# Expert biases of a mixture-of-experts FFN: added by VectorE from an fp32 copy on every partition, in place of a TensorE product

## The edit

The biases are held in fp32 on all 128 partitions. Two DMAs broadcast them from DRAM once the last product of the cross attention is done. The matmul against the ones goes, and with it the ones, the split into parts, GpSimd's memset of the bias tile and the four DMAs into it. VectorE adds the bias in two new instructions per tile, from PSUM into two new SBUF tiles, hsum (128x512) and ysum (128x256), which ScalarE reads in place of PSUM. For that VectorE also reads the tile's expert number into a register.

```diff
@@ -500,6 +495,9 @@
             weights(7)
             sp.dma_start(out[B * T:B * T + P, :], pad[:, 0:D]).then_inc(padded, 16)
             sp.dma_start(slot_in[E * CAP:ROWS, :], pad[:]).then_inc(padded, 16)
+            sp.wait_ge(x_filled, x_item(B - 1, X_O))
+            sp.dma_start(bias[:, 0:E * H], eb1.partition_broadcast(P)).then_inc(bias_in, 16)
+            sp.dma_start(bias[:, E * H:], eb2.partition_broadcast(P)).then_inc(bias_in, 16)
             store_x2(B - 1)
 
             sp.wait_ge(pads_s, 1)
...
@@ -884,14 +882,14 @@
 
             def hidden(i, e, slot):
                 pe.wait_ge(xT_lo, done(i))
-                pe.wait_ge(sil_s, done(i - 2))
+                pe.wait_ge(hsum_s, done(i - 2))
                 o = psum[:, 2 + slot, :]
                 for k in range(KD):
                     for n, (a, w) in enumerate(PAIRS):
-                        mm(o, xT[:, slot, a, k * P:(k + 1) * P],
+                        last = mm(o, xT[:, slot, a, k * P:(k + 1) * P],
                            w12[:, bass.ds(e, 1), 0, w, k * H:(k + 1) * H].rearrange("p a f -> p (a f)"),
-                           k == 0 and n == 0, False)
-                mm(o, ones2[:], bias[:, bass.ds(e * H, H)], False, True).then_inc(l1_f, 1)
+                           k == 0 and n == 0, k == KD - 1 and n == 2)
+                last.then_inc(l1_f, 1)
 
             def turn_hidden(i, slot):
                 pe.wait_ge(sil_s, done(i))
...
@@ -903,14 +901,14 @@
 
             def output(i, e, slot):
                 pe.wait_ge(hT_lo, done(i))
-                pe.wait_ge(y_s, done(i - 2))
+                pe.wait_ge(ysum_s, done(i - 2))
                 o = psum[:, 6 + slot, 0:D]
                 for k in range(KH):
                     for n, (a, w) in enumerate(PAIRS):
-                        mm(o, hT[:, slot, a, k * P:(k + 1) * P],
+                        last = mm(o, hT[:, slot, a, k * P:(k + 1) * P],
                            w12[:, bass.ds(e, 1), 1, w, k * D:(k + 1) * D].rearrange("p a f -> p (a f)"),
-                           k == 0 and n == 0, False)
-                mm(o, ones2[:], bias[:, bass.ds(e * D + E * H, D)], False, True).then_inc(l2_f, 1)
+                           k == 0 and n == 0, k == KH - 1 and n == 2)
+                last.then_inc(l2_f, 1)
 
             experts = {}
 
...
@@ -1254,11 +1251,6 @@
             dve.sem_inc(z_by_dve, z_all["dve"])
             V.memset(mhalf[:], -0.5)
             V.memset(eps4[:], 4 * EPS)
-            V.memset(ones1[:], 0.0).then_inc(ones_s, 1)
-            dve.wait_ge(ones_s, 1)
-            V.memset(ones1[0:2, :], 1.0).then_inc(ones_s, 1)
-            dve.wait_ge(ones_s, 2)
-            V.tensor_copy(ones2[:], ones1[:])
             V.memset(ones1b[:], 1.0)
             V.memset(onesb[:], 1.0).then_inc(setup, 1)
             def low_const(n, w, raw):
...
@@ -1323,11 +1315,6 @@
             low_const(C_O, w_o[:], o_raw)
             dve.drain().then_inc(x_by_dve, 1)
             r_y(0)
-            dve.wait_ge(ld["ffn"], 2 * 16)
-            V.tensor_copy(b_parts[:, 0, :], b_raw[:]).then_inc(b_parts_s, 1)
-            dve.wait_ge(b_parts_s, 1)
-            V.tensor_tensor(b_parts[:, 1, :], b_raw[:], b_parts[:, 0, :].bitcast(f32), ALU.subtract
-                            ).then_inc(b_parts_s, 1)
             turn(1, True, True, False)
             with dve.Fori(2, B - 1) as i:
                 turn(i, True, True, True)
...
@@ -1408,6 +1395,23 @@
                 V.tensor_tensor(w_tile[:, bass.ds(i, 1)], w_part[:, slot, 0:1], w_part[:, slot, 1:2], ALU.add
                                 ).then_inc(picked, 1)
 
+            experts = {}
+
+            def expert(i):
+                return dve.value_load(tab[0:1, 0, bass.ds(i, 1)], min_val=0, max_val=E - 1)
+
+            def add_hidden(i, e, slot):
+                dve.wait_ge(l1_f, done(i))
+                dve.wait_ge(sil_s, done(i - 2))
+                V.tensor_tensor(hsum[:, slot, :], psum[:, 2 + slot, :], bias[:, bass.ds(e * H, H)], ALU.add
+                                ).then_inc(hsum_s, 1)
+
+            def add_out(i, e, slot):
+                dve.wait_ge(l2_f, done(i))
+                dve.wait_ge(y_s, done(i - 2))
+                V.tensor_tensor(ysum[:, slot, :], psum[:, 6 + slot, 0:D], bias[:, bass.ds(e * D + E * H, D)], ALU.add
+                                ).then_inc(ysum_s, 1)
+
             def number(i, place):
 
                 dve.wait_ge(freed, i + 1)
...
@@ -1415,15 +1419,23 @@
 
             def step(i, half, k, rows=True, out=True, turned=True):
                 slot = k % 2
+                if k == 0:
+                    experts[k] = expert(i)
+                if out:
+                    add_out(i - 3, experts[k - 3] if k > 2 else expert(i - 3), 1 - slot)
                 if rows:
                     low_rows(i + 1, 1 - slot)
                     pick_weight(i + 1, half + slot, 1 - slot)
+                add_hidden(i, experts[k], slot)
+                if k < 3:
+                    experts[k + 1] = expert(i + 1)
                 if out:
                     number(i - 3, (k + 1) % 4)
                 if turned:
                     low_hidden(i - 1, 1 - slot)
 
             dve.wait_ge(tab_s, 2)
+            dve.wait_ge(bias_in, 2 * 16)
             low_rows(0, 0)
             pick_weight(0, 0, 0)
             step(0, 0, 0, out=False, turned=False)
...
@@ -1436,8 +1448,11 @@
             for k in range(3):
                 step(FT - 4 + k, FT // 2 - 2 + k // 2, k)
             step(FT - 1, FT // 2 - 1, 3, rows=False)
+            add_out(FT - 3, expert(FT - 3), 1)
             low_hidden(FT - 1, 1)
             for i in range(FT - 3, FT):
+                if i > FT - 3:
+                    add_out(i, expert(i), i % 2)
                 number(i, i % 4)
 
 
...
@@ -1664,9 +1679,9 @@
                 A.activation(xT[:, slot, 0, :], psum[:, slot, 0:KD * P], ACT.Copy).then_inc(xT_hi, 1)
 
             def silu(i, slot):
-                act.wait_ge(l1_f, done(i))
+                act.wait_ge(hsum_s, done(i))
                 act.wait_ge(hT_f, done(i - 2))
-                A.activation(hid[:, slot, :], psum[:, 2 + slot, :], ACT.Silu).then_inc(sil_s, 1)
+                A.activation(hid[:, slot, :], hsum[:, slot, :], ACT.Silu).then_inc(sil_s, 1)
 
             def high_hidden(i, slot):
                 act.wait_ge(hT_f, done(i))
...
@@ -1674,10 +1689,10 @@
                 A.activation(hT[:, slot, 0, :], psum[:, 4 + slot, :], ACT.Copy).then_inc(hT_hi, 1)
 
             def weigh(i, place):
-                act.wait_ge(l2_f, done(i))
+                act.wait_ge(ysum_s, done(i))
                 act.wait_ge(freed, i + 1)
                 act.wait_ge(picked, i + 1)
-                A.activation(yo[:, place, :], psum[:, 6 + place % 2, 0:D], ACT.Copy, scale=w_tile[:, bass.ds(i, 1)]
+                A.activation(yo[:, place, :], ysum[:, place % 2, :], ACT.Copy, scale=w_tile[:, bass.ds(i, 1)]
                              ).then_inc(y_s, 1)
 
             def step(i, half, k, rows=True, out=True, turned=True):
...
@@ -1770,13 +1785,6 @@
                 turn(i, True, True, True)
             turn(B - 1, True, True, True)
             turn(B, False, True, True)
-            pool.wait_ge(x_filled, x_item(B - 1, X_O))
-            pool.wait_ge(b_parts_s, 2)
-            G.memset(bias[:].bitcast(f32), 0.0).then_inc(zeros_s, 1)
-            pool.wait_ge(zeros_s, 1)
-            for part in range(2):
-                pool.dma_start(bias[part:part + 1, 0:E * H], b_parts[:, part, 0:E * H // P]).then_inc(bias_in, 16)
-                pool.dma_start(bias[part:part + 1, E * H:], b_parts[:, part, E * H // P:]).then_inc(bias_in, 16)
             turn(B + 1, False, False, True)
 
 
```

More of the change, by code:

```diff
@@ L108, in build @@
         tab = sb("tab", [P, 3, FT], i32)
-        b_raw = sb("b_raw", [P, E * (H + D) // P])
-        b_parts = sb("b_parts", [P, 2, E * (H + D) // P], f32r)
-        ones2 = sb("ones2", [P, P], f32r)
         ident = sb("ident", [P, P])
@@ L181, in build @@
         dec = s1("dec", [P, NH])
-        ones1 = s1("ones1", [P, P])
         ones1b = s1("ones1b", [P, P], bf16)
@@ L242, in build @@
         w12 = s2("w12", [P, E, 2, 2, KD * H], f32r)
-        bias = s2("bias", [P, E * (H + D)], f32r)
+        bias = s2("bias", [P, E * (H + D)])
         xt = s2("xt", [P, 2, ROW])
@@ L246, in build @@
         hid = s2("hid", [P, 2, H])
+        hsum = s2("hsum", [P, 2, H])
+        ysum = s2("ysum", [P, 2, D])
         hT = s2("hT", [P, 2, 2, KH * P], f32r)
@@ L252, in build @@
         yi = s2("yi", [P, 4], u32)
-        ld = {n: sem("ld_" + n) for n in ("ident", "rot", "decay", "const", "wqk", "wv", "wg", "wp", "ws", "wt", "wo", "r", "r2", "ffn")}
+        ld = {n: sem("ld_" + n) for n in ("ident", "rot", "decay", "const", "wqk", "wv", "wg", "wp", "ws", "wt", "wo", "r", "r2")}
         r_filled = sem("r_filled")
@@ L267, in build @@
         setup = sem("setup")
-        ones_s = sem("ones_s")
```

(13 more changed lines are left out.)

## What the kernel has to compute

```python
t = x.reshape(b * f, d)                                   # 4096 x 256
logits = _silu(t @ rw1 + rb1) @ rw2 + rb2                  # 8 experts
vals, idx = jax.lax.top_k(logits, K)                       # K = 2
...
w = jax.nn.softmax(masked, axis=1)
eh = _silu(jnp.einsum('td,edh->teh', t, ew1) + eb1[None])  # eb1: 8 x 512
eo = jnp.einsum('teh,ehd->ted', eh, ew2) + eb2[None]       # eb2: 8 x 256
y = t + jnp.einsum('te,ted->td', w, eo)
```

## The kernel as it stood

| what | us |
|---|---|
| median of 3 runs (lowest to highest) | 1158.11 (1155.27 to 1161.88) |
| the profiled execution's own time | 1160.17 |
| its span | 1158.1 |
| TensorE busy, from 1000 to 1050 us | 50.00 of 50, at a granted clock of 1.00 |
| VectorE busy, from 1000 to 1050 us | 24.11 of 50 |
| ScalarE busy, from 1000 to 1050 us | 24.03 of 50 |
| GpSimd busy, from 1000 to 1050 us | 20.11 of 50 |
| one tile of stage two in the chain of waits, 1090.33 to 1094.16 | 3.83 |
| norm_rows of 128x256 out of xc, line 974: median and longest of 32 | 0.412 and 5.208 |
| last matmul, start | 1139.9 |

### Its profile

One profiled execution on the slowest core, in us unless ns is written; L12 is line 12 of the kernel. 1 busy time (PEld: TensorE's weight loads), 2 busy tenths in 40 slices (PEclk: granted clock), 3 DMA queues, 4 the chain that ended last, 5 costly groups with the idle time before them and its releaser, 6 DMA issues.

```text
span 1158.1 us, 28579 instructions
## 1 busy us (share of the span) xinstructions
PE 1017.9 (88%) x8480; PEld 868.6 (75%) x8481; DVE 798.6 (69%) x2148; ACT 575.9 (50%) x1416; POOL 360.1 (31%) x322
## 2 busy tenths in 40 slices
PE   4589999999999999999999999996439999999993
PEld 3478877778777777777787777875329999999993
DVE  5667878878788787787877878775855444444441
ACT  3244646446465464654645546556414444444441
POOL 1021232332432324323143241330413434434342
PEclk9789999999999999999999999997659999999997
DMA  6110110101101011010110101117124444444442
GB/s 196 65 33 1 42 51 24 44 18 41 58 19 41 18 41 59 18 41 18 41 59 18 41 18 41 51 64 266 29 75 65 69 68 70 67 72 68 70 65 28
DMA packets 46253, 62.94 MB, mean 54 GB/s; under 512 B 7936, under 2 KB 38672, under 8 KB 46096
## 3 DMA queue, kind: packets, MB, share of 16 engines
q1 hardware_dynamic: 31632, 44.01, 12.2%
q0 software_dynamic: 14016, 18.01, 9.6%
q10 hardware_dynamic: 576, 0.53, 0.2%
HBM read 39.01 MB, written 23.48 MB: 54 GB/s over the span
## 4 chain that ended last, share of the span: by engine, by line
PE 61%; DVE 23%; issue 8%; ACT 3%; DMA 3%; POOL 2%; DVEq 1%; SPq 0%; POOLq 0%; ACTq 0%
PE psum L537 55%; DVE R L1022 3%; PE psum L900 3%; DVE xn L974 3%; DVE stats L965 2%; DVE pT L1092 2%; PE psum L881 1%; DMA out<-yo,yi 1%; PE psum L554 1%; DVE xn L1066 1%; POOL rstd L1718 1%; DVE xc L1129 1%; DVE xb L1046 1%; DVE rot_a L998 1%; DVE oh L1168 1%
## 5 line engine op out<-in xcount | busy, mean ns | idle before, releaser
L1798 POOL DMA_INDIRECT out<-yo,yi x72 | 111.5, 1549 | 188.8 <-DMA out<-yo,yi 149.7
L1521 ACT ACTIVATE pr<-psum,nmx 128x256 f32<-128x256 f32 x256 | 118.0, 486 | 48.3 <-DVE nmx L1080 48.3
L537 PE MATMUL psum<-w,xT 128*128 x432 | 120.4, 415 | 0.4 <-DVE xT L1391 0.4
L537 PE MATMUL psum<-w,hT 128*128 x864 | 120.0, 288 | 0.3 <-issue 0.2
L1751 POOL DMA_INDIRECT slot_in<-xn,posu x64 | 67.0, 1047 | 170.2 <-DVE posu L1198 155.6
L537 PEld LDWEIGHTS psum<-w,hT 128*128 128x128 f32 x864 | 106.8, 189 | 0.7 <-issue 0.7
L1396 DVE TENSOR_TENSOR hT<-psum,hT 128x512 fp32r<-128x512 f32 x72 | 49.8, 692 | 77.2 <-ACT hT L1674 77.2
L1674 ACT ACTIVATE hT<-psum 128x512 fp32r<-128x512 f32 x72 | 43.1, 599 | 93.3 <-PE psum L900 93.3
L537 PEld LDWEIGHTS psum<-w,xT 128*128 128x128 f32 x432 | 77.3, 192 | 14.3 <-issue 0.8
L1728 POOL TENSOR_TENSOR ctx_l<-ctx_raw,ctx_h 128x1024 fp32r<-128x1024 f32 x16 | 38.1, 2382 | 160.2 <-ACT ctx_h L1507 160.2
L1080 DVE TENSOR_REDUCE nmx<-psum 128x2 f32<-128x512 f32 x128 | 79.6, 686 | 8.7 <-PE psum L537 7.5
(11 more groups left out here) (212 smaller groups left out, 2632.6 us busy)
## 6 DMA issues: line engine op xcount, KB each, us to landing
xt<-slot_in SPq DMA_DIRECT2D x72, 130.0 KB, 2.1
ctx_raw<-in_ctxT SPq DMA_DIRECT2D x16, 512.0 KB, 3.4
w<-in_ew SPq DMA_DIRECT2D x16, 512.0 KB, 6.4
xa<-in_x SPq DMA_DIRECT2D x16, 256.0 KB, 3.7
out<-xc SPq DMA_DIRECT2D x16, 256.0 KB, 2.1
mrow<-in_maskrow SPq DMA_DIRECT2D x16, 128.0 KB, 3.6
out<-yo,yi POOLq DMA_INDIRECT x72
pr<-in_wsT SPq DMA_DIRECT2D x1, 1024.0 KB, 9.9
```

The source lines that it names most:

```text
L537: return nc.tensor.matmul(o, l, r, start=first, stop=last)
L1521: ins = A.activation(pr[:, h, :], xbank(n)[:, g * T:(g + 1) * T], ACT.Exp, bias=nmx[:, t, h:h + 1], accum_out=rsum[:, t, h:h + 1])
L1798: G.indirect_dma_start(out[:, :], bass.IndirectOffsetOnAxis(ap=yi[:, k:k + 1], axis=0), yo[:, k, :], None, compute_op=ALU.add).then_inc(ad ...
```

## Expected

The prediction took TensorE to bound stage two. From 1158.1 us it took 23.5 for the matmuls and 4.8 for the memset, added 0.7 for the tail, and reached about 1130.5, given as 1131 us, range 1125 to 1147.

## Measured

Run time went down by 1.2%.

The kernel after the change took 1142.79 us (median of 4 runs, 1139.77 to 1144.50), beside 1157.93 us (4 runs) for the kernel before. The ratio is 0.9875, with a 95% interval from 0.9854 to 0.9897. In a second set of runs on another chip it took 1136.25 us (5 runs, 1135.80 to 1140.63), beside 1158.77 us: a ratio of 0.9822, from 0.9796 to 0.9848. So the medians differ by 15.1 and 22.5 us. The profiled execution took 1142.49 us, and its span is 1140.7 us.

What follows compares the result with a forecast made beforehand.

Steps and rivals of the forecast that it cites:

- TensorE bounds the loop, and two matmuls less are worth 0.35 us a tile: Stage two: TensorE's period falls from 3.83 to about 3.48 us, 23.5 us over the 67 tiles ahead of the tail.
- VectorE stays under TensorE's period: Stage two: VectorE's busy time per tile rises from 1.85 to 2.97 us, under 3.48 us, with small slack.
- The way to a slower time: Stage two: VectorE becomes the bound at over 3.95 us a tile, costing 8 us, about 1162 us; slower: chance 0.03.
- The tail starts 0.7 us later against TensorE: End of stage two: number stands behind the hidden layer's addition, so the output additions by DMA may start 0.7 us later.
- the term for the loop: Stage two's tiles ahead of the tail: 23.5 us gained from two matmuls less, with 0.7 us lost at the tail.
- Without the memset about 4.8 us go: Between the stages: GpSimd's 5.21 us memset stretches a VectorE normalisation of median 0.41 us; removing it saves about 4.8 us.
- The broadcast of the biases is free: Between the stages: the 3 MB broadcast runs while DMA queues are nearly idle and should land before stage two reads.
- The sum: Whole kernel: 1158.1 - 23.5 - 4.8 + 0.7, about 1130.5 us, given as 1131 us.

## Afterwards

### Why the prediction was right and where it was too high

The kernel got faster, as forecast, and the 1142.79 us lie within the range of 1125 to 1147 us. But the likeliest time was given as 1131 us: a gain of 27 us, where 15 us were measured, and 22.5 us when the same kernel was timed on a second chip. The main cause of the gain is the two bias matmuls that left TensorE: in a kernel with neither them nor the additions, the loop over tiles was 24.65 us shorter than before. What is missing against the forecast is, as its main part, VectorE's register reads of the expert number: with those left out the kernel took 1132.6 us.

**TensorE bounds the loop, and two matmuls less are worth 0.35 us a tile.** Right for the kernel before and for the price. With the matmuls gone and no additions on VectorE, TensorE's period fell from 3.83 to 3.47 us in the trace. From the fourth tile to the start of the tail that saved 24.65 us, where 23.5 us were forecast.

**VectorE stays under TensorE's period.** This is the step that failed. I added the busy time of the two new instructions and got 2.97 us a tile against 3.48. The busy time was no mistake: from 900 to 1100 us VectorE was busy for 155.45 of 200 us, 2.80 us in each 3.60 us tile. But VectorE's queue also spent time on work that isn't counted as busy. The change makes seven reads of an expert number from SBUF into a VectorE register in four tiles. They leave gaps of 1.36, 0.36 and 0.21 us that no semaphore ends, the first of them behind the loop's branch, and with them four tiles take 14.40 us on VectorE, over TensorE's 13.88 us. The forecast named the reads and gave them no price in its sum. With every read made twice the kernel took 1196.9 us, and four tiles took 17.99 us: 0.51 us for each further read. With none, the loop's stretch fell from 248.8 to 241.8 us, and VectorE waited for TensorE and ScalarE again. That run also left out the arithmetic on the number, which wasn't tried by itself, and TensorE's queue reads the number too, which no run left out. The way to a slower time that the forecast named, VectorE over 3.95 us a tile through its register reads, is real: doubling the reads went there, at 4.50 us a tile, but the change itself stopped at 3.60. Between 3.48 and 3.95 us a tile the forecast had no case.

**The tail starts 0.7 us later against TensorE.** Right: from the transposes of the last tile to the first output addition of the tail (that of tile 67) it was 2.78 us before and 3.63 us after. What the sum lacks is a second cost of the additions. Without the reads the additions cost 3.3 us from the fourth tile to the tail (241.84 against 238.57 us without additions): 0.7 us is this later tail, and 2.6 us are a TensorE period of 3.50 and not 3.47 us, whose cause was not tried. So the term for the loop, 23.5 less 0.7 = 22.8 us, is made of 24.65 for the matmuls less 3.3 for the additions less 6.9 for the reads: 14.45 us.

**Without the memset about 4.8 us go.** Right for the stretch between the stages. From the last result of the cross attention to the first tile load it was 33.89 us before and 28.48 us after, and with the memset put back into the kernel after it was 34.09 us. The pair of normalisations takes 5.53 us with the memset and 0.74 us without. Here a rule of the Trainium skill bears out the reading: the page "SBUF — State Buffer", section "Who interferes with whom", says that VectorE and GpSimd share one pair of ports to SBUF, that a tensor_scalar in a two-port mode and a GpSimd instruction can't hold it together, and that the loser is blocked for the other's whole instruction. The trace agrees: the normalisation took 5.208 us beside a memset of 5.207 us, and its median is 0.41 us. Which ports it used, no run here shows. Most of the rest of the stretch is eight small matmuls of the router: they took 1.88 us at a granted clock of 0.50 (the lower level, 1.2 GHz) before and with the memset back, where TensorE had been idle for 9.5 us ahead of the transposes before them, and 1.06 us in the kernel after, at 1.00 (2.4 GHz) behind an idle time of 6.1 us. How much reaches the whole is less sure: in one set of runs the kernel with the memset back stood at 1142.4 us and the one without at 1136.3, but over all sets the medians of nine runs each are 1142.85 and 1140.25 us.

**The broadcast of the biases is free.** Right as far as the trace goes: it is issued at about 822 us, its two parts land in 7.1 and 9.2 us, and the first tile is loaded at 852.3 us. The stretch around it was 28.5 us in four of the five profiles without a memset; in the fifth a normalisation waited 3.24 us for a DMA of rows while the broadcast ran, which made it 31.2. Whether the broadcast held that DMA up is open.

**The sum.** 1130.5 us would have been near the kernel without register reads (1132.6 us) and that without additions (1130.4 us). The likeliest time was thus that of a change whose VectorE part is nearly free. The range held because it was wide enough for a loss that its sum didn't have.

The 6.5 us between the two medians of the kernel after don't come from the loop. In their profiles the loop differs by 0.2 us and the stretch between the stages by 0.03 us. The rest lies in the start of the program up to the last batch (2.9 us), the first tiles of stage two (2.7 us) and the tail (0.6 us). In the slower profile the granted clock was 0.76 from 0 to 50 us and 0.86 from 50 to 110 us, in the quicker one 0.83 and 0.94. In the first tiles the slower one waited 1.94 us for the rows of the third tile, the quicker one 0.43 us, and the six matmuls behind them took 2.91 us in place of 1.80, at a granted clock of 0.50 (1.2 GHz) and 0.90.

### What to carry to other kernels

When work moves from the bound engine to another, add up that engine's whole step in program order, with the register reads and waits between its instructions, and not its busy time: here VectorE was busy for 2.80 us in a period of 3.60 us. Count reads of a table into a register as work of the engine that makes them, at about 0.5 us each where nothing runs ahead of them, and look for a value that is read twice (the same expert number is read for hsum and again for ysum; one read for both wasn't tried here). A chain of waits that stays on the bound engine doesn't prove that it sets the pace: compare the starts of the same groups from turn to turn (0.13 and 0.35 us from the transposes to the next matmuls).

### What the runs showed of the hardware

A read of one number from SBUF into a VectorE register occupied its queue for two pieces of 0.31 and 0.18 us, 0.61 us from read to read. One read behind a running 0.68 or 0.69 us instruction left a gap of 0.1 to 0.4 us; two in a row left gaps of 0.73 to 1.36 us, the longest where the loop's branch of 0.4 us stood ahead of them. A GpSimd memset of 5.21 us held a 0.41 us VectorE tensor_scalar from SBUF to SBUF for its whole length, in all three profiles that have both. The granted clock was 1.00 from 900 to 1100 us with and without the reads, also where they were doubled and TensorE was busy for only 44.6 of 50 us.
